# Transposing the normalised tokens of a routing stage with VectorE's block transposes

## The chip, the cores and the metric

The kernel runs on one core of a Trainium2 chip. Five engines work side by side and meet at semaphores: TensorE (PE in the profile; PEld is its loading of weights), VectorE (DVE), ScalarE (ACT), GpSimd (POOL) and SyncE (SP), which issues transfers. The metric is the device time of one execution in microseconds (us), the median of several runs; less is better.

## The reference, cut to what matters

The whole program is a cross-attention over a window of keys, followed by a mixture of 32 experts of which each token uses 8. In the part that the change touches, the attention's output is multiplied by `W_o` and added to `x`, each token is normalised, and the normalised token is multiplied by the gate's matrix to choose its experts:

```python
x = x + _L0_xattn_ref(_layernorm(x, axis=-1), ctx_2048, ...)   # ends with: return out @ W_o
...
x2d = hidden_states.reshape(T, D)            # layernorm(x): 4096 tokens x 1024
router_logits = x2d @ gate_kernel            # 1024 x 32
routing_weights = jax.nn.softmax(router_logits, axis=-1)
routing_weights, selected_experts = jax.lax.top_k(routing_weights, TOP_K)
```

A matmul on TensorE sums over partitions, so the product with the gate needs each token tile with its features on the partitions: the tile of 128 tokens x 1024 features has to be transposed.

## The kernel before, in words

The program runs four stages one after the other: compression (tiles named `a_`), attention (`b_`), projection and routing (`c_`), experts (`d_`). The change lies in `project_and_route`, the `c_` stage, which the trace shows from about 2349 to 3170 us.

That stage walks over 32 tiles `t` of 128 tokens; the middle 24 of them run in a loop whose body holds four tiles. Every engine has its own `step(t, i)`, and its program order is written out by hand:

- **SyncE** loads the attention output of tile t + 2 (`c_raw`) once tile t's was split, writes the new `x` and the normalised tile (`xn`, to `x1n` in memory) when they are ready, and loads `x` for tile t + 2.
- **ScalarE** makes the high part of tile t + 1 (`split`), copies tile t - 1's transposes from the two PSUM banks `tp` to `xnT` in two halves (`route`, L1102), takes the square root of the variance of tile t (`deviation`), and the exponentials of tile t - 1 (`weights`).
- **TensorE** multiplies tile t by the first half of `W_o` (`project(t, i, 0)`: 16 heads, three matmuls each at L60 to L62, because each operand is split in a high and a low part), then transposes `xn` of tile t - 1 into `tp` with eight matmuls against the identity (`turn`, L1164), counts expert members of tile t - 2 with two small matmuls (`counts`, L1181 and L1182), multiplies by the second half of `W_o` (`project(t, i, 1)`), and makes the logits of tile t - 1 from `xnT` and the gate (`route`, L1173).
- **VectorE** makes the low part of tile t + 1 (`split`, L67), gives places to the entries of tile t - 2 (`place_entries`, L1272 to L1286, which begins with the counts), adds the two halves of the projection to `x` (`residual`, L1219; the second half is the last thing TensorE's projection of tile t makes), normalises (`norm`, L1225 to L1238, which writes `xn`), and picks the experts of tile t - 1 (`choose`, L1245 to L1266).
- **GpSimd** scatters the entries of tile t - 2 into the table, eight indirect transfers for each tile (L1085).

There is one `xn`, one `xnT`, two `acc` banks (one for each half of the projection), two `tp` banks, and one bank each for logits and counts. Semaphores hold them apart: `xn_ok` (a tile's `xn` is written), `tp_ok` (a bank of transposes is done), `tp_out` (it was copied to `xnT`), `logit_ok` (the logits are done, so `xnT` is free). After the loop, the last tile has a `turn`, `route` and `counts` of its own, with no projection beside them. In the `d_` stage VectorE has a transpose already: one instruction for a whole gathered tile (L1636), on tokens laid out so that 32 x 32 blocks suffice.

Of the kernel before, what the change touches and what calls it, by code (L numbers as in the profile page):

```python
# [12 lines left out]
ACT = mybir.ActivationFunctionType  # L13
# [3 lines left out]
P = 128  # L17
# [13 lines left out]
LT = L // P  # L31
TT = T // P
# [4 lines left out]
BLOCK = 32  # L37
QUARTERS = P // BLOCK
# [922 lines left out]
def project_and_route(nc, x, wo_copy, W_gate, ident_in, before_in, numbers_in, outT, out, x1n, table, tile_table):  # L961
    PIECE = 2
    with ExitStack() as ctx:
# [10 lines left out]
        xn, xnT = mem.sb("xn", [P, D]), mem.sb("xnT", [P, DC, P])  # L974
# [16 lines left out]
        logit_ps, count_ps = misc[0][:, 0:E], misc[1][:, 0:2 * E]  # L991

        names = ("consts_in", "wo_hi", "wo_lo", "split_hi", "split_lo", "acc_ok", "x1_ok",
                 "norm_at", "var_ok", "sd_ok", "xn_ok", "xn_out", "tp_ok", "tp_out", "logit_ok",
                 "logit_out", "top_ok", "top_at_ok", "top_f_ok", "chosen_ok", "member_ok", "ntop_ok", "w8_ok", "winv_ok",
                 "entry_w", "entry_n", "count_ok", "rank_ok", "picked_ok", "place_ok", "slot_f_ok", "slot_ok", "scattered",
                 "count_out", "chain", "dve_at", "pool_at", "table_ok", "x1_out", "tile_out")
        sem = {n: mem.sem(n) for n in names}
# [19 lines left out]
        def is_first(t):  # L1018
            return isinstance(t, int) and t == 0
# [72 lines left out]
        @block.scalar  # L1092
        def _(act):
            def split(t, i):
                act.wait_ge(raw_in[i % 2], (t - i % 2) * (RAW_IN // 2) + RAW_IN)
                act.activation(oT[i % 2][0][:], raw[i % 2][:], ACT.Copy).then_inc(sem["split_hi"], 1)

            def route(t, i):

                for n in range(2):  # L1100
                    act.wait_ge(sem["tp_ok"], t * 2 + n + 1)
                    act.activation(xnT[:, n * 4:(n + 1) * 4, :], tp[n][:].rearrange("p (c q) -> p c q", q=P),  # L1102
                                   ACT.Copy).then_inc(sem["tp_out"], 1)

            def weights(t, i):
                act.wait_ge(sem["ntop_ok"], t + 1)
                act.activation(w8[:], top[:], ACT.Exp, bias=ntop[:, 0:1], accum_out=wsum[:, 0:1]).then_inc(sem["w8_ok"], 1)

            def deviation(t):
                act.wait_ge(sem["var_ok"], t + 1)  # L1110
                act.activation(sd[:], var[:], ACT.Sqrt).then_inc(sem["sd_ok"], 1)

            for g in range(GROUPS):
                act.dma_start(raw[0][:, g * GH:(g + 1) * GH, :], oT_h[0][g][:, :, 0:P]).then_inc(raw_in[0], 16)
            split(0, 0)
            for k in range(H // PIECE):
                heads = slice(k * PIECE, (k + 1) * PIECE)
                act.wait_ge(wo_in[k], 16)
                act.activation(wo[0][:, heads, :], wo[1][:, heads, :].bitcast(F32), ACT.Copy).then_inc(sem["wo_hi"], 1)

            def step(t, i):
                if not (isinstance(t, int) and t == TT - 1):
                    split(t + 1, (i + 1) % LT)
                if not is_first(t):
                    route(t - 1, (i - 1) % LT)
                deviation(t)
                if not is_first(t):
                    weights(t - 1, (i - 1) % LT)

            trips(act, step)  # L1130
            route(TT - 1, LT - 1)
            weights(TT - 1, LT - 1)

        @block.tensor
        def _(pe):

            def project_head(i, n, h):
                return split_product(pe, acc[n][:], [a[:, h, :] for a in oT[i % 2]],
                                     [a[:, h, n * BANK:(n + 1) * BANK] for a in wo], h == 0, h == H - 1)

            def project_first():

                pe.wait_ge(sem["split_lo"], 1)
                for h in range(H):
                    if h % PIECE == 0:
                        pe.wait_ge(sem["wo_lo"], h // PIECE + 1)
                    for n in range(2):
                        mm = project_head(0, n, h)
                        if h == H - 1:
                            mm.then_inc(sem["acc_ok"], 1)  # L1150

            def project(t, i, n):
                pe.wait_ge(sem["split_lo"], t + 1)
                pe.wait_ge(sem["x1_ok"], t * 2 - 2 + n + 1)
                for h in range(H):
                    mm = project_head(i, n, h)
                mm.then_inc(sem["acc_ok"], 1)

            def turn(t):
                pe.wait_ge(sem["xn_ok"], t + 1)  # L1160
                if not is_first(t):
                    pe.wait_ge(sem["tp_out"], t * 2)
                for c in range(DC):
                    mm = pe.transpose(tp[c // 4][:, c % 4 * P:(c % 4 + 1) * P], xn[:, c * P:(c + 1) * P], ident[:])  # L1164
                    if c % 4 == 3:
                        mm.then_inc(sem["tp_ok"], 1)

            def route(t):
                pe.wait_ge(sem["tp_out"], t * 2 + 2)
                if not is_first(t):  # L1170
                    pe.wait_ge(sem["logit_out"], t)
                for c in range(DC):
                    mm = pe.matmul(logit_ps, xnT[:, c, :], gate[:, c, :], start=(c == 0), stop=(c == DC - 1))  # L1173
                mm.then_inc(sem["logit_ok"], 1)

            def counts(t, i):

                pe.wait_ge(sem["member_ok"], t + 1)
                if not is_first(t):
                    pe.wait_ge(sem["count_out"], t)  # L1180
                pe.matmul(count_ps[:, 0:E], before[:], member[i % 2][:], start=True, stop=True)  # L1181
                pe.matmul(count_ps[:, E:2 * E], ones[:], member[i % 2][:], start=True, stop=True,  # L1182
                          skip_group_check=True).then_inc(sem["count_ok"], 1)

            def step(t, i):
                if is_first(t):
                    project_first()
                    pe.wait_ge(sem["consts_in"], (4 + DC) * 16)
                    pe.wait_ge(sem["pool_at"], 2)
                    return  # L1190
                project(t, i, 0)
                turn(t - 1)
                if not (isinstance(t, int) and t == 1):
                    counts(t - 2, (i - 2) % LT)
                project(t, i, 1)
                route(t - 1)

            trips(pe, step)
            counts(TT - 2, LT - 2)
            turn(TT - 1)  # L1200
            route(TT - 1)
            counts(TT - 1, LT - 1)

        @block.vector
        def _(dve):
            dve.memset(count[:], 0.0).then_inc(sem["dve_at"], 1)

            def split(t, i):
                dve.wait_ge(sem["split_hi"], t + 1)
                low_part(dve, oT[i % 2][1][:], raw[i % 2][:], oT[i % 2][0][:]).then_inc(sem["split_lo"], 1)  # L1210
# [10 lines left out]
            def norm(t, i):  # L1221
                buf = x1[i % 2]
                dve.wait_ge(sem["x1_ok"], t * 2 + 2)
                for n in range(2):
                    o = dve.bn_stats(stats[:, n, :], buf[:, n * BANK:(n + 1) * BANK])  # L1225
                o.then_inc(sem["norm_at"], 1)
                dve.wait_ge(sem["norm_at"], t * 3 + 1)
                dve.sem_inc(sem["dve_at"], 1)
                dve.bn_aggr(mv[:], stats[:].rearrange("p a s -> p (a s)")).then_inc(sem["norm_at"], 1)
                dve.wait_ge(sem["norm_at"], t * 3 + 2)  # L1230
                dve.tensor_scalar(var[:], mv[:, 1:2], EPS, None, ALU.add).then_inc(sem["var_ok"], 1)
                dve.wait_ge(sem["sd_ok"], t + 1)
                dve.reciprocal(rstd[:], sd[:]).then_inc(sem["norm_at"], 1)
                dve.wait_ge(sem["norm_at"], t * 3 + 3)
                if not is_first(t):
                    dve.wait_ge(sem["xn_out"], t * 16)
                    dve.wait_ge(sem["tp_ok"], t * 2)
                dve.tensor_scalar(in_order, buf[:].rearrange("p (c a j) -> p c a j", a=QUARTERS, j=BLOCK), mv[:, 0:1],  # L1238
                                  rstd[:, 0:1], ALU.subtract, ALU.mult).then_inc(sem["xn_ok"], 1)

            def choose(t, i):

# [51 lines left out]
            dve.wait_ge(sem["consts_in"], (4 + DC) * 16)  # L1294

            def step(t, i):
                if not (isinstance(t, int) and t == TT - 1):
                    split(t + 1, (i + 1) % LT)
                if not (isinstance(t, int) and t < 2):
                    place_entries(t - 2, (i - 2) % LT)  # L1300
                residual(t, i)
                norm(t, i)
                if not is_first(t):
                    choose(t - 1, (i - 1) % LT)
# [451 lines left out]
```

## Time and profile before

| | |
|---|---|
| median of 3 runs | 6745.62 us (6744.23 to 6748.0) |
| the profiled execution's own time | 6744.73 us |
| its span, first to last instruction | 6742.9 us |
| busy: PE, PEld, DVE, ACT, POOL | 97%, 86%, 52%, 38%, 31% |
| mean granted clock of TensorE | 0.99 of full speed |
| routing stage | about 2349 to 3170 us |

A share of busy time is an average over four stages; what one stage's change is worth has to be read from that stage's own rows. A TensorE instruction's duration includes its way through the array, and the next one starts before it ends: successive 128 x 512 matmuls start 0.23 us apart though each is given 0.39 us. What a TensorE instruction occupies is therefore read from start to start.

### The profile page before, as it was taken

The numbers are of one execution on the slowest core, as the hardware profiler recorded it, in microseconds if no ns is written. First come the engines' busy times: TensorE is split into PE (matmuls) and PEld (weight loads), VectorE is DVE, ScalarE is ACT, GpSimd is POOL, SyncE is SP. The second block draws the span as 40 slices with busy tenths as digits, with TensorE's granted clock in tenths as the row PEclk, the third lists the DMA queues.
The fourth block names the chain that finished last, engine by engine and source line by source line (L and its number), as shares of the span: only waits on it lengthen the run. The fifth ranks groups of instructions, "written<-read, shape, count | busy, mean of one in ns | idle before, by whom it ended". The sixth has DMA issues, their size and how long they took to land.

```text
span 6742.9 us, 117013 instructions
## 1 busy us (share of the span) xinstructions
PE 6562.7 (97%) x33628; PEld 5808.4 (86%) x33629; DVE 3518.8 (52%) x6639; ACT 2590.3 (38%) x4522; POOL 2085.7 (31%) x1999
## 2 busy tenths in 40 slices
PE   7989999999999899997999999999999999999999
PEld 6768888888888688886999999999999999999998
DVE  5657777777777643343444444444444444444443
ACT  3456666666666522222223232322223223332322
POOL 0010000100100023333445454444545545554553
PEclk9999999999999999998999999999999999999999
DMA  6442222122212233332545454555546545554553
GB/s 211 183 159 96 82 96 74 69 96 82 82 61 84 101 119 102 105 109 97 123 109 137 109 137 110 128 119 125 122 109 153 122 109 137 138 137 109 128 118 71
DMA packets 526342, 768.83 MB, mean 114 GB/s; under 512 B 217024, under 2 KB 352321, under 8 KB 526146
## 3 DMA queue, kind: packets, MB, share of 16 engines
q1 hardware_dynamic: 253218, 473.89, 20.8%
q0 software_dynamic: 110016, 292.17, 19.9%
q10 hardware_dynamic: 163040, 1.95, 1.4%
q8 instruction: 33, 0.54, 0.0%
q14 instruction: 35, 0.29, 0.0%
HBM read 527.10 MB, written 250.09 MB: 115 GB/s over the span
## 4 chain that ended last, share of the span: by engine, by line
PE 52%; DMA 0%; issue 0%; ACTq 0%; POOL 0%; DVE 0%; SPq 0%; ACT 0%; DVEq 0%; POOLq 0%
PE d_gate L61 6%; PE d_up L61 6%; PE d_gate L60 6%; PE d_gate L62 6%; PE d_up L60 6%; PE d_up L62 6%; PE d_yps L62 6%; PE d_yps L61 6%; PE d_yps L60 6%; PE d_hturn L1582 1%; DMA d_raw<-in_L_ffn_down_proj 0%; DMA out_rows<-d_y,d_slots 0%; ACTq L1505 0%; POOL d_x L1454 0%; DMA d_x<-x1n,d_rows 0%
## 5 line engine op out<-in xcount | busy, mean ns | idle before, releaser
L1454 POOL DMA_INDIRECT d_x<-x1n,d_rows x1088 | 1105.6, 1016 | 357.7 <-issue 346.7
L1464 POOL DMA_INDIRECT out_rows<-d_y,d_slots x272 | 478.5, 1759 | 1440.6 <-issue 1045.1
L60 PE MATMUL d_gate<-d_w_hi,d_xT_hi 128*128 128x384 f32 x2176 | 759.3, 349 | 44.2 <-DVE d_xT_lo L67 43.2
L61 PE MATMUL d_gate<-d_w_lo,d_xT_hi 128*128 128x384 f32 x2176 | 739.1, 340 | 0.0
L61 PE MATMUL d_up<-d_w_lo,d_xT_hi 128*128 128x384 f32 x2176 | 737.1, 339 | 0.0
L62 PE MATMUL d_gate<-d_w_hi,d_xT_lo 128*128 128x384 f32 x2176 | 736.5, 338 | 0.0
L60 PE MATMUL d_up<-d_w_hi,d_xT_hi 128*128 128x384 f32 x2176 | 735.2, 338 | 0.0
L62 PE MATMUL d_up<-d_w_hi,d_xT_lo 128*128 128x384 f32 x2176 | 734.9, 338 | 0.0
L1513 ACT ACTIVATE d_xT_hi<-d_turned 128x512 fp32r<-128x512 f32 x544 | 313.9, 624 | 944.8 <-PE d_up L62 835.4
L60 PE MATMUL d_yps<-d_w_hi,d_hT_hi 128*128 128x512 f32 x1632 | 644.3, 395 | 2.1 <-DVE d_hT_lo L67 2.1
L62 PE MATMUL d_yps<-d_w_hi,d_hT_lo 128*128 128x512 f32 x1632 | 645.1, 395 | 0.0
L61 PE MATMUL d_yps<-d_w_lo,d_hT_hi 128*128 128x512 f32 x1632 | 644.4, 395 | 0.0
L1679 DVE TENSOR_TENSOR d_inner<-d_silu,d_up 128x384 f32<-128x384 f32 x272 | 150.5, 553 | 904.6 <-PE d_up L62 798.0
L778 ACT ACTIVATE b_probs<-b_probs,b_nmax 128x512 f32<-128x512 f32 x512 | 371.0, 725 | 369.1 <-DVE b_nmax L847 367.2
L1538 ACT ACTIVATE d_silu<-d_gate 128x384 f32<-128x384 f32 x272 | 133.7, 492 | 962.7 <-PE d_gate L62 962.7
L1636 DVE STREAM_TRANSPOSE d_turned<-d_x 128x1024 f32<-128x1024 f32 x272 | 338.4, 1244 | 297.4 <-issue 279.8
L1650 DVE TENSOR_SCALAR d_y<-d_yps,d_slots 128x512 f32<-128x512 f32 x272 | 204.1, 750 | 541.5 <-PE d_yps L62 535.1
L60 PEld LDWEIGHTS d_gate<-d_w_hi,d_xT_hi 128*128 128x128 f32 x2176 | 411.2, 189 | 44.9 <-DVE d_xT_lo L67 41.7
L60 PE MATMUL c_acc<-c_wo_hi,c_oT_hi 128*128 128x512 f32 x1024 | 405.7, 396 | 22.4 <-DVE c_wo_lo L67 22.2
L1085 POOL DMA_INDIRECT table<-c_entry,c_slot x256 | 247.7, 967 | 552.7 <-DVE c_slot L1284 477.0
L847 DVE CUSTOM_DVE_ANT_0 b_probs<-b_scores,b_mask 128x512 f32<-128x512 f32 x512 | 350.7, 685 | 127.3 <-PE b_scores L693 124.5
L61 PEld LDWEIGHTS d_gate<-d_w_lo,d_xT_hi 128*128 128x128 f32 x2176 | 411.3, 189 | 0.0
(239 smaller groups left out, 14877.6 us busy)
## 6 DMA issues: line engine op xcount, KB each, us to landing
d_raw<-in_L_ffn_gate_proj SPq DMA_DIRECT2D x64, 768.0 KB, 5.8
d_raw<-in_L_ffn_up_proj SPq DMA_DIRECT2D x64, 768.0 KB, 6.4
d_raw<-in_L_ffn_down_proj SPq DMA_DIRECT2D x64, 768.0 KB
outT<-b_out SPq DMA_DIRECT2D x129, 256.0 KB, 2.0
c_raw<-outT SPq DMA_DIRECT2D x124, 256.0 KB, 5.0
b_qc_hi<-qcT_hi SPq DMA_DIRECT2D x32, 768.0 KB, 4.3
b_qc_lo<-qcT_lo SPq DMA_DIRECT2D x32, 768.0 KB, 5.8
d_tokens<-table ACTq DMA_DIRECT2D x1088, 0.5 KB
```

Source lines behind the costliest of these rows:

```text
L60: pe.matmul(out, lhsT_hi, rhs_hi, start=start, stop=False)
L61: pe.matmul(out, lhsT_hi, rhs_lo, start=False, stop=False)
L62: return pe.matmul(out, lhsT_lo, rhs_hi, start=False, stop=stop)
L778: act.activation(probs[i][:, t, :], probs[i][:, t, :], ACT.Exp, bias=nmax[:, i, t:t + 1], scale=-1.0, accum_out=rsum[:, i, t:t + 1]).then_ ...
L847: dve.tensor_tensor_reduce(probs[i][:, t, :], s_ps[t % SB][:], mask[odd][:, t, :], -SCALE, 3e38, ALU.add, ALU.min, nmax[:, i, t:t + 1]).th ...
L1085: pool.indirect_dma_start(table, bass.IndirectOffsetOnAxis(slot[i % 2][:, k:k + 1].bitcast(U32), 0), entry[i % 2][:, k, :], None).then_inc ...
L1454: pool.indirect_dma_start(xg[i % 2][:, n, :], None, x1n.rearrange("t (a d) -> (t a) d", a=QUARTERS), bass.IndirectOffsetOnAxis(rows[i][:, ...
L1464: pool.indirect_dma_start(out, bass.IndirectOffsetOnAxis(slots[i][:, 0:1].bitcast(U32), 0), y[i % 2][:], None, compute_op=ALU.add).then_in ...
L1513: act.activation(xT[0][:, half, :], turned[:, half, :], ACT.Copy).then_inc(x_hi, 1)
L1636: dve.transpose(turned[:].rearrange("p c (n q) -> p c n q", q=BLOCK), xg[i % 2][:].rearrange("p n (c j) -> p c n j", j=BLOCK)).then_inc(x_ ...
L1650: dve.tensor_scalar(y[i % 2][:, BANK:D], y_ps[1][:], slots[i][:, 1:2].bitcast(F32), None, ALU.mult).then_inc(y1_out, 1)
L1679: dve.tensor_tensor(inner[:], silu[:], u_ps[:, 0:M], ALU.mult).then_inc(inner_ok, 1)
```

## The change

TensorE's `turn(t - 1)` goes out of its step, and so does ScalarE's copy `route(t - 1, ...)` out of its own. VectorE's step gains `turn(t - 1)` as its first act: 16 `transpose` instructions on blocks of 32 partitions x 8 x 32 elements, each from one quarter of `xn`'s partitions to one quarter of `xnT`'s; the last raises `turned_ok`. It waits for `xn_ok` of that tile and for `logit_ok` of the tile before it. TensorE's logits now wait for `turned_ok`. `norm` no longer waits for `tp_ok`. The last tile keeps the old way (`turn_last`, `route_last`). The semaphore `tp_out` is gone from the list of names and `turned_ok` is new.

```diff
--- before.py
+++ after.py
...
@@ -1095,12 +1095,12 @@
                 act.wait_ge(raw_in[i % 2], (t - i % 2) * (RAW_IN // 2) + RAW_IN)
                 act.activation(oT[i % 2][0][:], raw[i % 2][:], ACT.Copy).then_inc(sem["split_hi"], 1)
 
-            def route(t, i):
+            def route_last():
 
                 for n in range(2):
-                    act.wait_ge(sem["tp_ok"], t * 2 + n + 1)
+                    act.wait_ge(sem["tp_ok"], n + 1)
                     act.activation(xnT[:, n * 4:(n + 1) * 4, :], tp[n][:].rearrange("p (c q) -> p c q", q=P),
-                                   ACT.Copy).then_inc(sem["tp_out"], 1)
+                                   ACT.Copy).then_inc(sem["turned_ok"], 1)
 
             def weights(t, i):
                 act.wait_ge(sem["ntop_ok"], t + 1)
@@ -1121,14 +1121,12 @@
             def step(t, i):
                 if not (isinstance(t, int) and t == TT - 1):
                     split(t + 1, (i + 1) % LT)
-                if not is_first(t):
-                    route(t - 1, (i - 1) % LT)
                 deviation(t)
                 if not is_first(t):
                     weights(t - 1, (i - 1) % LT)
 
             trips(act, step)
-            route(TT - 1, LT - 1)
+            route_last()
             weights(TT - 1, LT - 1)
 
         @block.tensor
@@ -1156,17 +1154,18 @@
                     mm = project_head(i, n, h)
                 mm.then_inc(sem["acc_ok"], 1)
 
-            def turn(t):
-                pe.wait_ge(sem["xn_ok"], t + 1)
-                if not is_first(t):
-                    pe.wait_ge(sem["tp_out"], t * 2)
+            def turn_last():
+                pe.wait_ge(sem["xn_ok"], TT)
                 for c in range(DC):
                     mm = pe.transpose(tp[c // 4][:, c % 4 * P:(c % 4 + 1) * P], xn[:, c * P:(c + 1) * P], ident[:])
                     if c % 4 == 3:
                         mm.then_inc(sem["tp_ok"], 1)
 
             def route(t):
-                pe.wait_ge(sem["tp_out"], t * 2 + 2)
+                if isinstance(t, int) and t == TT - 1:
+                    pe.wait_ge(sem["turned_ok"], TT + 1)
+                else:
+                    pe.wait_ge(sem["turned_ok"], t + 1)
                 if not is_first(t):
                     pe.wait_ge(sem["logit_out"], t)
                 for c in range(DC):
@@ -1189,7 +1188,6 @@
                     pe.wait_ge(sem["pool_at"], 2)
                     return
                 project(t, i, 0)
-                turn(t - 1)
                 if not (isinstance(t, int) and t == 1):
                     counts(t - 2, (i - 2) % LT)
                 project(t, i, 1)
@@ -1197,7 +1195,7 @@
 
             trips(pe, step)
             counts(TT - 2, LT - 2)
-            turn(TT - 1)
+            turn_last()
             route(TT - 1)
             counts(TT - 1, LT - 1)
 
@@ -1234,9 +1232,19 @@
                 dve.wait_ge(sem["norm_at"], t * 3 + 3)
                 if not is_first(t):
                     dve.wait_ge(sem["xn_out"], t * 16)
-                    dve.wait_ge(sem["tp_ok"], t * 2)
                 dve.tensor_scalar(in_order, buf[:].rearrange("p (c a j) -> p c a j", a=QUARTERS, j=BLOCK), mv[:, 0:1],
                                   rstd[:, 0:1], ALU.subtract, ALU.mult).then_inc(sem["xn_ok"], 1)
+
+            def turn(t):
+                dve.wait_ge(sem["xn_ok"], t + 1)
+                if not is_first(t):
+                    dve.wait_ge(sem["logit_ok"], t)
+                blocks = xn[:].rearrange("p (c q) -> p c q", q=P)
+                for a in range(QUARTERS):
+                    for j in range(QUARTERS):
+                        last = dve.transpose(xnT[j * BLOCK:(j + 1) * BLOCK, :, a * BLOCK:(a + 1) * BLOCK],
+                                             blocks[a * BLOCK:(a + 1) * BLOCK, :, j * BLOCK:(j + 1) * BLOCK])
+                last.then_inc(sem["turned_ok"], 1)
 
             def choose(t, i):
 
@@ -1294,6 +1302,8 @@
             dve.wait_ge(sem["consts_in"], (4 + DC) * 16)
 
             def step(t, i):
+                if not is_first(t):
+                    turn(t - 1)
                 if not (isinstance(t, int) and t == TT - 1):
                     split(t + 1, (i + 1) % LT)
                 if not (isinstance(t, int) and t < 2):
```

## Rows read from the trace of the kernel before

**Rows 1.** The page, part 1: busy us (share of span) xinstructions by engine.

```profile
PE 6562.7 (97%) x33628; PEld 5808.4 (86%) x33629; DVE 3518.8 (52%) x6639; ACT 2590.3 (38%) x4522; POOL 2085.7 (31%) x1999
```

**Rows 2.** Windows, routing stage: us, engines' busy us (xinstructions), PE clock, DMA share, GB/s.

```profile
2500.00:2600.00 100.00, 100.00 (x496) 84.33 (x495) 41.16 (x112) 25.79 (x33) 30.93 (x32) 1.00 0.36 110
```

**Rows 3.** Timeline of TensorE around tile 5's transposes: start us, us, operation.

```profile
2507.01 0.40 PE L62 MATMUL c_acc<-c_wo_hi,c_oT_lo 128*128 128x512 f32 x1
2507.25 1.04 PE L1164 MATMUL c_tp<-c_ident,c_xn 128*128 128x128 f32 x8
2508.12 0.18 PE L1181 MATMUL c_misc<-c_member,c_before 128*128 128x32 bf16 x1
2508.15 0.18 PE L1182 MATMUL c_misc<-c_member,c_ones 128*128 128x32 bf16 x1
2508.17 0.48 PE L60 MATMUL c_acc<-c_wo_hi,c_oT_hi 128*128 128x512 f32 x1
2508.49 0.40 PE L61 MATMUL c_acc<-c_wo_lo,c_oT_hi 128*128 128x512 f32 x1
```

**Rows 4.** Timeline of TensorE, one tile later, the same place.

```profile
2531.88 1.04 PE L1164 MATMUL c_tp<-c_ident,c_xn 128*128 128x128 f32 x8
```

**Rows 5.** Timeline of TensorE, tile 0: transposes with no counting matmuls behind.

```profile
2384.02 0.39 PE L62 MATMUL c_acc<-c_wo_hi,c_oT_lo 128*128 128x512 f32 x1
2384.25 1.03 PE L1164 MATMUL c_tp<-c_ident,c_xn 128*128 128x128 f32 x8
...
2385.36 0.40 PE L61 MATMUL c_acc<-c_wo_lo,c_oT_hi 128*128 128x512 f32 x1
```

**Rows 6.** Groups by line, whole run: busy us, mean ns of one, idle before.

```profile
L1636 DVE STREAM_TRANSPOSE d_turned<-d_x 128x1024 f32<-128x1024 f32 x272 | 338.4, 1244 | 297.4 <-issue 279.8 <-DMA d_x<-x1n,d_rows 17.3
...
L1102 ACT ACTIVATE c_xnT<-c_tp 128x512 f32<-128x512 f32 x64 | 34.9, 595 | 201.2 <-PE c_tp L1164 201.2
...
L1164 PE MATMUL c_tp<-c_ident,c_xn 128*128 128x128 f32 x256 | 34.1, 277 | 0.0
...
L1275 DVE TENSOR_TENSOR c_picked<-c_chosen,c_rank 128x256 f32<-128x256 f32 x32 | 13.3, 416 | 0.0
```

**Rows 7.** Timeline of VectorE, the step around it, with idle before each.

```profile
2501.05 0.23 DVE L1266 TENSOR_SCALAR c_entry<-c_w,c_winv 128x8 f32<-128x8 f32 x1
2501.62 2.29 DVE L67 TENSOR_TENSOR c_oT_lo<-c_raw,c_oT_hi 128x2048 fp32r<-128x2048 f32 x1 [0.35 <-ACT c_oT_hi L1096]
2508.36 0.19 DVE L1272 TENSOR_TENSOR c_rank<-c_misc,c_count 128x32 f32<-128x32 f32 x1 [4.45 <-PE c_misc L1182]
...
2510.09 0.69 DVE L1219 TENSOR_TENSOR c_x<-c_x,c_acc 128x512 f32<-128x512 f32 x1
2519.35 0.69 DVE L1219 TENSOR_TENSOR c_x<-c_x,c_acc 128x512 f32<-128x512 f32 x1 [8.57 <-PE c_acc L62]
```

**Rows 8.** Timeline of GpSimd, the scatters of one tile: first and last of eight.

```profile
2510.81 0.97 POOL L1085 DMA_INDIRECT table<-c_entry,c_slot  x1 [14.76 <-DVE c_slot L1284]
...
2519.72 0.96 POOL L1085 DMA_INDIRECT table<-c_entry,c_slot  x1 [0.30 <-issue]
```

**Rows 9.** Timeline of TensorE: starts before tile 5's transposes and after its logits.

```profile
2502.48 0.39 PE L60 MATMUL c_acc<-c_wo_hi,c_oT_hi 128*128 128x512 f32 x1
...
2506.56 0.39 PE L60 MATMUL c_acc<-c_wo_hi,c_oT_hi 128*128 128x512 f32 x1
...
2520.85 0.48 PE L60 MATMUL c_acc<-c_wo_hi,c_oT_hi 128*128 128x512 f32 x1
2521.17 0.39 PE L61 MATMUL c_acc<-c_wo_lo,c_oT_hi 128*128 128x512 f32 x1
...
2523.70 0.39 PE L60 MATMUL c_acc<-c_wo_hi,c_oT_hi 128*128 128x512 f32 x1
```

**Rows 10.** Timeline of VectorE, expert stage, a transpose with no idle before it.

```profile
3345.55 0.55 DVE L67 TENSOR_TENSOR d_hT_lo<-d_hturn,d_hT_hi 128x384 fp32r<-128x384 f32 x1
3346.01 1.24 DVE L1636 STREAM_TRANSPOSE d_turned<-d_x 128x1024 f32<-128x1024 f32 x1
```

More of the change, by code:

```diff
@@ L993, in project_and_route @@
         names = ("consts_in", "wo_hi", "wo_lo", "split_hi", "split_lo", "acc_ok", "x1_ok",
-                 "norm_at", "var_ok", "sd_ok", "xn_ok", "xn_out", "tp_ok", "tp_out", "logit_ok",
+                 "norm_at", "var_ok", "sd_ok", "xn_ok", "xn_out", "turned_ok", "tp_ok", "logit_ok",
                  "logit_out", "top_ok", "top_at_ok", "top_f_ok", "chosen_ok", "member_ok", "ntop_ok", "w8_ok", "winv_ok",
```

## The prediction

> **What bounds the kernel now.** I read the page's shares first, then the stage's windows, then the timelines of TensorE and VectorE side by side over one tile. TensorE is busy 97% of the span and VectorE 52% [rows 1], but that is a mean over four stages. In the routing stage the windows show TensorE busy for the whole of every 100 us at the full granted clock, and VectorE for some 41 us of 100 [rows 2]. (The row shown is one of seven alike, from 2400 to 3100.) The timeline says the same from start to start: the transposes of tile 5 begin at 2507.25 and those of tile 6 at 2531.88 [rows 3, 4], so a tile takes 24.63 us, and nothing stands between TensorE's instructions in it. TensorE sets the pace of this stage. The others wait for it: in the same tile VectorE sits idle 0.35 us before its split, 4.45 us before the counts, and 8.57 us before the second half of the residual [rows 7]; ScalarE's copies waited 201.2 us for the transposes in all [rows 6]. So whatever TensorE no longer issues in the middle of this stage should shorten it, if VectorE's new work fits in its idle time and nobody on TensorE's way comes to wait for VectorE.
>
> **What is removed from TensorE.** 31 of the 32 tiles lose their eight transposes (the last keeps them). Their duration is 277 ns each [rows 6], but they are pipelined, so I count from start to start. In tile 5 the first starts at 2507.25 and the next instruction, the first counting matmul, at 2508.12: 0.87 us for eight, 0.11 us each [rows 3]. The other way to see it: from the L62 matmul in front (2507.01) to the first L61 behind (2508.49) is 1.48 us with transposes and counts. Tile 0, which has no counts behind its transposes, takes 2385.36 - 2384.02 = 1.34 us for the same stretch [rows 5]. With neither it would be two starts of 0.23, some 0.45 us. So the transposes are worth at most 1.48 - 0.45 = 1.03 us, if the counts, too, vanished behind the projection. At the low end, the counts' first weights no longer load behind a transpose and show some 0.1 us (the span of the counts themselves up to the next L61, 2508.12 to 2508.49, less one start of 0.23, is 0.14): 0.77 us. I take the direct reading, 0.87, because the same instructions stand on both sides of it: a 512-wide matmul covers the loading of the counts' weights as a transpose did. 31 x 0.87 = 27.0 us; the bounds are 31 x 0.77 = 23.9 and 31 x 1.03 = 31.9.
>
> The Trainium skill ("TensorE: Matmul & The Clock Gate", Part 4: PE-mode transpose) gives about 275 ns for a transpose in a kernel's context, and a saving counted by that price would be 68 us. The rows have the same figure as a duration, and show that it is not what one occupies.
>
> **What is removed from ScalarE.** Two copies of 595 ns for each of these tiles [rows 6]. ScalarE waited for them and nobody on the path waited for ScalarE there; I price this at nothing.
>
> **What is added to VectorE.** 16 block transposes for each tile, 256 elements on each of 32 partitions. The trace has no such shape; the bounds come from neighbours. The one transposing row, 128 x 1024, takes 1244 ns for 1024 elements [rows 6], so a quarter of it is 311 ns: 16 x 0.31 = 5.0 us if they queue without loss. A VectorE instruction with 256 elements in each partition takes 416 ns in this stage [rows 6], fixed part included: 16 x 0.42 = 6.7 us. I take 6.7, as each instruction writes another quarter than the one before and I see no row that shows such ones overlapping. The far bound is 1.24 us each, 19.9 us a tile, if the price hung on the instruction and not on its size.
>
> **Where that goes.** The idle time ahead of VectorE's work is 0.35 + 4.45 + 8.57 = 13.4 us a tile; the tile gets 0.87 shorter, so 12.5 us are there for 16 instructions, and VectorE sets the pace only from 0.78 us each. With 6.7 us the step runs: choice of tile 4 ends at 2501.28, transposes to 2508.0, split (2.3 us) to 2510.3, places (1.7 us, from 2508.36 to 2510.09 today) to 2512.0, first residual to 2512.7, and then 5.7 us are left until the second residual's matmuls end near 2518.5 [rows 7].
>
> **Who waits behind them.** The two waits that the transposes bring, for `xn_ok` and `logit_ok`, are met: VectorE itself wrote `xn` a step earlier and has already read the logits in question. Queued behind them on VectorE are four things. The split's low part ends some 6.4 us later than today's 2503.9; TensorE wants it at the next tile's first half, 2520.85 today [rows 9], about 2520 then, so 9 us remain. The load of raw data that waits for the split belongs to a later step of SyncE and is issued after the `xn` write as before. The places come 1.9 us later, and GpSimd with its eight scatters, from 2510.81 to 2520.7 after 14.76 us of idle [rows 8]; that has room. The first residual ends 1.9 us later and releases TensorE's next first half, with 7 us to spare. The logits, which now wait for the transposes, come after the second half, 10 us behind them. If that cover were gone, each microsecond beyond it would cost 31 us. The tail of the stage keeps the old instructions; I price it at nothing.
>
> **The sum.** Against the profiled execution: 6744.73 - 27.0 = 6717.7 us (span 6742.9 - 27.0 = 6715.9, and 1.8 us around it). The median lies 0.9 us above that execution, which gives 6718.6; I say 6718. That is 0.4% less; about 0.2%, 13.5 us, is what a measurement of this kernel can tell from no change.
>
> **The rivals.**
>
> *VectorE becomes the bound: slower.* If a block transpose costs as much as the whole-tile one, 1.24 us, VectorE needs 24.63 - 13.37 + 19.9 = 31.2 us a tile, 6.5 more than today's tile: 31 x 6.5 = 203 us, some 6948 us. For it speaks that the transposes of the expert stage have 297.4 us of idle in front of them, 279.8 of it put down to issue [rows 6], about 1 us for each of 272; if that were a price of the instruction, it would be far over the 0.78 us from which this rival decides. Against it: one of them starts at 3346.01, while the instruction before it runs from 3345.55 for 0.55 us [rows 10]; it had no such gap, so the gap looks like that stage's register work. And all other 256-element rows here lie near 0.42 us. The Trainium skill ("VectorE: DVE Perf Modes", the section on the trn2 errata and Rules for kernel authors) speaks against the change on this side: it puts a fixed cost on every small VectorE instruction, advises tiles of 512 elements or more, and would leave a 128 x 128 transpose to TensorE. The trace agrees that 256 elements cost more than a quarter of 1024 (0.42 against 0.31 us), but the idle time covers it. Chance 0.06.
>
> *Part of it given back.* Some stretches of TensorE run a little slower while other engines work: from 2521.17 to 2523.70 eleven matmuls start 0.230 us apart where eighteen from 2502.48 to 2506.56 start 0.227 us apart [rows 9]. If VectorE's transposes did that over 6.7 us, some 30 matmuls, it would cost 0.1 us a tile, 3 us in all: about 6721. A loss of twice to four times that, by a mechanism that I don't see in these rows, would end between 6721 and 6731. Chance of a gain that small but over 13.5 us: 0.09.
>
> *Nothing comes of it.* TensorE's freed time becomes a wait, for the split or a residual, of at least 0.43 us a tile. The margins above, 7 and 9 us, speak against it. About 6745, within 0.2%. Chance 0.05.
>
> *The whole duration is saved.* If a transpose held TensorE for its 277 ns, 31 x 8 x 0.277 = 68.7 us would go: 6676. The starts in [rows 3] exclude that nearly: the eight and both counts fit into 0.92 us. The price of the page named above is this case. Chance 0.02.
>
> **How the numbers follow.** The forecast, with its bounds 23.9 to 31.9, has 0.78, and gives 6713 to 6721. The range adds 2 us below for the spread between executions and reaches to 6727 above, into the case of part given back; what is left out (a smaller gain, none, slower, the full duration) is under 2 in 10. Faster by over 0.2%: 0.78 + 0.09 + 0.02 = 0.89; within 0.2%: 0.05; slower: 0.06.
>
> **What would show it.** TensorE's timeline should have counts right behind the first half's last L62, with the stretch from that L62 to the next L61 near 0.61 us, and tiles 23.76 us apart. VectorE's should show 16 transposes at the head of the step at 0.31 to 0.45 us each, idle time before the counts gone, and some 5 to 7 us of idle left before the second residual; ScalarE's L1102 only at the end. I am wrong if the transposes take over 0.78 us each, or if TensorE shows idle time with a releaser on VectorE in this stage.

## The result, and the profile after

| | before | after |
|---|---|---|
| median of 6 runs | 6744.08 us (6743.53 to 6748.0) | 6717.96 us (6715.83 to 6721.46) |
| the profiled execution | 6744.73 us, span 6742.9 | 6718.16 us, span 6716.5 |
| ratio after to before | | 0.9961, 95% interval 0.995 to 0.9973 |

The change took 26.1 us between the medians and 26.6 us between the profiled executions; 27.0 was forecast, and 6718 us for the time.

The page, part 1, of the kernel after: busy us (share of the span) xinstructions, beside [rows 1].

```profile
PE 6536.2 (97%) x33380; PEld 5777.3 (86%) x33381; DVE 3727.0 (55%) x7135; ACT 2557.3 (38%) x4460; POOL 2098.5 (31%) x1999
```

TensorE has 248 instructions less, 31 x 8, and 26.5 us less busy time. VectorE has 496 more, 31 x 16, and 208 us more. A shorter time with more busy engines: the work went from the engine that sets the pace to one that had idle time.

The timeline of TensorE after, around the same place in two tiles, beside [rows 3, 4]:

```profile
2503.44 0.39 PE L62 MATMUL c_acc<-c_wo_hi,c_oT_lo 128*128 128x512 f32 x1
2503.67 0.19 PE L1180 MATMUL c_misc<-c_member,c_before 128*128 128x32 bf16 x1
2503.70 0.18 PE L1181 MATMUL c_misc<-c_member,c_ones 128*128 128x32 bf16 x1
2503.73 0.48 PE L60 MATMUL c_acc<-c_wo_hi,c_oT_hi 128*128 128x512 f32 x1
2504.05 0.40 PE L61 MATMUL c_acc<-c_wo_lo,c_oT_hi 128*128 128x512 f32 x1
...
2527.43 0.19 PE L1180 MATMUL c_misc<-c_member,c_before 128*128 128x32 bf16 x1
```

The counts follow the L62 matmul after 0.23 us, as the transposes did before, and the stretch from that L62 to the next L61 is 0.61 us where it was 1.48. From one tile's counts to the next one's is 23.76 us, where it was 24.63.

The timeline of VectorE after, the step of the same stretch, beside [rows 7]:

```profile
2497.41 0.23 DVE L1274 TENSOR_SCALAR c_entry<-c_w,c_winv 128x8 f32<-128x8 f32 x1
2497.54 7.17 DVE L1245 STREAM_TRANSPOSE c_xnT<-c_xn 32x256 f32<-32x256 f32 x16
2504.75 2.29 DVE L67 TENSOR_TENSOR c_oT_lo<-c_raw,c_oT_hi 128x2048 fp32r<-128x2048 f32 x1
2506.96 0.18 DVE L1280 TENSOR_TENSOR c_rank<-c_misc,c_count 128x32 f32<-128x32 f32 x1
...
2508.67 0.69 DVE L1217 TENSOR_TENSOR c_x<-c_x,c_acc 128x512 f32<-128x512 f32 x1
2514.91 0.69 DVE L1217 TENSOR_TENSOR c_x<-c_x,c_acc 128x512 f32<-128x512 f32 x1 [5.55 <-PE c_acc L62]
```

The sixteen transposes take 7.17 us in a row. The two idle times of 0.35 and 4.45 us are gone, and the 8.57 us in front of the second residual have become 5.55. The windows of the stage (us, busy us of PE, PEld, DVE, ACT, POOL, granted clock, DMA share, GB/s), beside [rows 2], show that TensorE still waits for nobody:

```profile
2500.00:2600.00 100.00, 100.00 (x480) 83.00 (x480) 72.19 (x184) 19.95 (x24) 32.06 (x32) 1.00 0.40 119
```

### The profile page after: what moved, and what is told of

Read it like the earlier page. It is cut to its first block, busy times and chain, and to the rows that moved or that the text cites. A ratio compares the mean times of both kernels' runs of the same rounds, so it can differ in the third digit from the quotient of the medians.

```text
span 6716.5 us, 116860 instructions
## 1 busy us (share of the span) xinstructions
PE 6536.2 (97%) x33380; PEld 5777.3 (86%) x33381; DVE 3727.0 (55%) x7135; ACT 2557.3 (38%) x4460; POOL 2098.5 (31%) x1999
## 4 chain that ended last, share of the span: by engine, by line
PE 52%; DMA 0%; issue 0%; ACTq 0%; POOL 0%; DVE 0%; SPq 0%; ACT 0%; DVEq 0%; POOLq 0%
PE d_gate L61 6%; PE d_up L61 6%; PE d_gate L60 6%; PE d_gate L62 6%; PE d_up L62 6%; PE d_up L60 6%; PE d_yps L62 6%; PE d_yps L61 6%; PE d_yps L60 6%; PE d_hturn L1592 1%; DMA d_raw<-in_L_ffn_down_proj 0%; DMA out_rows<-d_y,d_slots 0%; ACTq L1515 0%; POOL d_x L1464 0%; DMA d_tokens<-table 0%
## 5 line engine op out<-in xcount | busy, mean ns | idle before, releaser
L61 PE MATMUL d_gate<-d_w_lo,d_xT_hi 128*128 128x384 f32 x2176 | 738.6, 339 | 0.0
L61 PE MATMUL d_up<-d_w_lo,d_xT_hi 128*128 128x384 f32 x2176 | 736.5, 338 | 0.0
L62 PE MATMUL d_gate<-d_w_hi,d_xT_lo 128*128 128x384 f32 x2176 | 736.2, 338 | 0.0
L62 PE MATMUL d_up<-d_w_hi,d_xT_lo 128*128 128x384 f32 x2176 | 734.5, 338 | 0.0
L62 PE MATMUL d_yps<-d_w_hi,d_hT_lo 128*128 128x512 f32 x1632 | 644.0, 395 | 0.0
L61 PE MATMUL d_yps<-d_w_lo,d_hT_hi 128*128 128x512 f32 x1632 | 643.4, 394 | 0.0
L61 PEld LDWEIGHTS d_gate<-d_w_lo,d_xT_hi 128*128 128x128 f32 x2176 | 411.2, 189 | 0.0
```

Source lines behind the costliest of these rows:

```text
L61: pe.matmul(out, lhsT_hi, rhs_lo, start=False, stop=False)
L62: return pe.matmul(out, lhsT_lo, rhs_hi, start=False, stop=stop)
```

## The experiments

All of them start from the changed kernel; times are medians, and differences are taken to its 6718.0 us.

### TensorE's transposes given back as dead work

```diff
...
                 project(t, i, 0)
+                turn_beside(t - 1)
...
```

(`turn_beside` makes the eight transposes into `tp`. `norm` waits for them, and nobody copies them to `xnT`.)

> TensorE gets its eight transposes of each tile back as dead work: they are written to the two banks and nobody copies them; VectorE's sixteen stay and are the ones that are used. Theory (the gain is what TensorE's transposes occupied from start to start, 0.87 us in each of 31 tiles, and nothing else): the whole gain goes, 6718 + 27 = 6745 us, tiles 24.63 us apart again, although ScalarE is still free of its copies. Rival (part of the gain came from ScalarE's freed copies, or from VectorE no longer waiting for TensorE's transposes): it stays between 6718 and 6735.

Measured: 6744.9 us, ratio to the kernel before 0.9999 (0.999 to 1.0009). The timeline of TensorE shows the transposes back in their place, 24.62 us apart:

```profile
2486.33 1.04 PE L1160 MATMUL c_tp<-c_ident,c_xn 128*128 128x128 f32 x8
2487.21 0.18 PE L1186 MATMUL c_misc<-c_member,c_before 128*128 128x32 bf16 x1
...
2510.95 1.04 PE L1160 MATMUL c_tp<-c_ident,c_xn 128*128 128x128 f32 x8
```

So TensorE's starts are the whole gain, within the 0.1% that the interval leaves open. ScalarE's copies, absent here, were worth nothing, and VectorE's sixteen transposes cost nothing.

### How much VectorE may take on: 24 and 32 transposes a tile

```diff
...
+                for out, a, j in [(spare, n // 4, n % 4) for n in range(8)] + [(xnT, n // 4, n % 4) for n in range(16)]:
...
```

(with `range(16)` in the first list for 32; each is the same block transpose.)

> As with twice, but only eight of the sixteen are repeated: 24 transposes, 10.75 us, which leaves some 1.95 us of idle before the second residual. Theory: the same time as the changed kernel, 6718 us within 3, and about 2 us of idle left. Rival (each microsecond that VectorE works costs TensorE something, by slower starts or later places): 3.6 us more work a tile would show, at least some us in 31 tiles.

> VectorE makes its sixteen block transposes twice in every tile, first into a spare tile, then into the real one. Sixteen took 7.17 us and 5.55 us of idle stood before the second residual, so 32 need 1.62 us more than there is. Theory (VectorE's work is free only up to its idle time, 12.7 us for the transposes in all): VectorE sets the pace, a tile of 23.76 + 1.62 = 25.4 us, 31 x 1.62 = 50 us more, about 6768 us, and the idle before the second residual is gone. Rival (something else absorbs or adds: the idle is not what protects): 6718 us, or far above 6768.

Measured with 24: 6717.4 us, ratio 0.9959 (0.9945 to 0.9972), no difference from the changed kernel. The timeline of its VectorE has 1.94 us of idle left, as expected:

```profile
2499.44 7.19 DVE L1244 STREAM_TRANSPOSE c_xnT<-c_xn 32x256 f32<-32x256 f32 x16
2510.59 0.69 DVE L1217 TENSOR_TENSOR c_x<-c_x,c_acc 128x512 f32<-128x512 f32 x1
2513.21 0.69 DVE L1217 TENSOR_TENSOR c_x<-c_x,c_acc 128x512 f32<-128x512 f32 x1 [1.94 <-PE c_acc L62]
```

Measured with 32: 6809.6 us, ratio 1.0094 (1.0079 to 1.011), 92 us more than the changed kernel where 50 were expected. The direction was right and the size was not. VectorE's timeline shows why. Both residuals follow each other without idle, as they should, but one step in four begins with a gap:

```profile
2510.01 7.18 DVE L1244 STREAM_TRANSPOSE c_xnT<-c_xn 32x256 f32<-32x256 f32 x16
...
2521.15 1.29 DVE L1217 TENSOR_TENSOR c_x<-c_x,c_acc 128x512 f32<-128x512 f32 x2
...
2563.61 7.18 DVE L1244 STREAM_TRANSPOSE c_spare<-c_xn 32x256 f32<-32x256 f32 x16 [9.86 <-issue]
...
2673.63 6.72 DVE L1244 STREAM_TRANSPOSE c_spare<-c_xn 32x256 f32<-32x256 f32 x15 [8.38 <-issue]
...
2783.22 7.18 DVE L1244 STREAM_TRANSPOSE c_spare<-c_xn 32x256 f32<-32x256 f32 x16 [7.89 <-issue]
...
2892.88 7.18 DVE L1244 STREAM_TRANSPOSE c_spare<-c_xn 32x256 f32<-32x256 f32 x16 [8.15 <-issue]
...
3003.47 7.18 DVE L1244 STREAM_TRANSPOSE c_spare<-c_xn 32x256 f32<-32x256 f32 x16 [8.89 <-issue]
```

The five gaps stand about 110 us apart, four tiles: the restarts of VectorE's loop, whose body holds four tiles. They sum to 43.2 us, which with the expected 50 makes 93. With 24 transposes the same five restarts have 0.2 us at most (engine line waited for: us in total, times, longest us):

```profile
DVE c_spare L1244 <- issue: 1.0, 5, 0.2
```

VectorE's queue for instructions (packets, MB, share of the DMA engines) had this row before and after the change and here:

```profile
q14 instruction: 35, 0.29, 0.0%
```

```profile
q14 instruction: 36, 0.29, 0.0%
```

```profile
q14 instruction: 62, 0.51, 0.0%
```

Counted in the programs without the semaphore instructions that stand by themselves, the body has 142 instructions in the kernel before, 207 in the changed one, 239 with 24 transposes and 271 with 32. Counted in the compiled programs, with every instruction of VectorE's stream, these are 162, 226, 258 and 290. The text goes on with the first count, as the expectations do. That q14 is VectorE's is inferred: it is the queue whose packets grew with this body.

### The same 32 in pairs

```diff
...
+                for out, a, j in [(o, n // 4, n % 4) for n in range(16) for o in (spare, xnT)]:
...
```

> Again 32 transposes in every tile, but in pairs: each block goes to the spare tile and straight after it to the same quarter of the real one, so that the second of a pair reads and writes the same quarters as the first. Theory (a block transpose waits for the one before it to finish only when it changes the quarter that it reads or writes; sixteen in a row started 0.448 us apart with 436 ns each, so they did not overlap): the second of a pair starts about 0.27 to 0.34 us after the first, all 32 take about 12 us, below the 12.7 us that are there, and the time stays near 6718 us. Rival (every block transpose occupies its 0.448 us whatever its neighbours): 14.3 us, 6768 us as with twice. The Trainium skill, VectorE: DVE Perf Modes, section Two Vector instructions with no wait between them, has such a rule: an instruction that writes another quadrant than the one before is held until all earlier ones have finished.

Measured: 6763.9 us, ratio 1.0027 (1.0017 to 1.0037), 46 us more. Taken by its time, this was the rival's; VectorE's timeline says otherwise:

```profile
2499.99 0.44 DVE L1244 STREAM_TRANSPOSE c_spare<-c_xn 32x256 f32<-32x256 f32 x1
2500.36 0.40 DVE L1244 STREAM_TRANSPOSE c_xnT<-c_xn 32x256 f32<-32x256 f32 x1
2500.77 0.43 DVE L1244 STREAM_TRANSPOSE c_spare<-c_xn 32x256 f32<-32x256 f32 x1
...
2515.01 0.69 DVE L1217 TENSOR_TENSOR c_x<-c_x,c_acc 128x512 f32<-128x512 f32 x1 [0.27 <-PE c_acc L62]
...
2554.20 0.43 DVE L1244 STREAM_TRANSPOSE c_spare<-c_xn 32x256 f32<-32x256 f32 x1 [8.94 <-issue]
```

The second of a pair starts 0.37 us after the first, before that one's 0.44 us are over, and the next pair 0.41 us later, when it has ended. That is less overlap than expected, but the 32 take 12.4 us instead of 14.3, and 0.27 us of idle are left. The loss is the gap at the restarts again.

### A shorter loop for VectorE

```diff
...
+        def trips_by_two(eng, step):
...
+            with eng.Fori(LT // 2, (TT - LT) // 2) as b:
+                for i in range(2):
+                    step(b * 2 + i, i)
...
-            trips(dve, step)
+            trips_by_two(dve, step)
...
```

(Two tiles in a body, for VectorE alone; once with the 32 transposes of e2_twice, once with the pairs of e4_pairs.)

> As e2_twice, but VectorE alone loops over two tiles at a time where it looped over four, so its loop's body has 138 instructions where it had 271. e2_twice ended at 6809.6 us, 42 us above what was expected of it, and VectorE stood idle 7.9 to 9.9 us, put down to issue, at five of the loop's restarts. Theory (two prices stand in e2_twice: 1.62 us a tile because VectorE's work doesn't fit, and a restart of a loop whose body is too long): the gaps fall to some tenths of a microsecond, and the time to 6718 + 50 = 6768 us, up to 6772 for the eleven short restarts. Rival (the gap belongs to the restart itself, or to the amount of VectorE's work): with twice as many restarts it stays at 6810 us or grows to some 6850.

> As e4_pairs, with VectorE's loop over two tiles at a time. There the 32 transposes took 12.4 us, less than the 12.7 us that are free, and the time was still 6764 us, with gaps of 8.5 to 9.1 us at five restarts. Theory: without the long body the whole loss goes, 6718 to 6724 us, although VectorE does 32 transposes in every tile. Rival (VectorE at the limit of its idle time costs TensorE by itself): it stays above 6740.

Measured: 6771.4 us (ratio 1.0042, 1.0027 to 1.0057) and 6717.9 us (0.996, 0.9945 to 0.9976). Both theories held. The waits of VectorE in the first have the restarts at 0.4 us at most:

```profile
DVE c_spare L1254 <- issue: 4.5, 12, 0.4
```

So e2_twice had two prices. One is VectorE's work beyond its idle time: 6771.4 - 6718.0 = 53 us, of which 4.5 us are the short restarts of the row above, as VectorE sets the pace here; some 49 us are left for 1.62 us a tile. The other is the gap at the restarts, 6809.6 - 6771.4 = 38 us; the five long gaps less the short ones, 43.2 - 4.5, are 39 us. And 32 transposes that fit, 12.4 us, cost nothing at all. The body starts at the same place of VectorE's program in both pairs of runs, so with this start the length of the body decides.

### A long body without the work

```diff
...
                 last.then_inc(sem["turned_ok"], 1)
+                for n in range(16):
+                    dve.memset(spare[:, n:n + 1], 0.0)
...
```

(`range(12)` and `range(13)` in the two runs behind it.)

> The changed kernel, with sixteen tiny writes (one element in each partition, to a spare tile) behind the transposes of every tile: about 1 us more work for VectorE, well within its 5.5 us, but a loop body of 271 instructions, as long as that of e2_twice. Theory (the length alone brings the gap): gaps of 8 to 10 us at five restarts; the first residual of such a tile then ends at about 9.7 us later than now, 2 to 3 us after TensorE wants it, so 5 times that, 10 to 16 us: 6728 to 6736 us. Rival (the gap comes from the transposes): no gap, 6718 us within 3. The Trainium skill, Runtime: NRT & Kernel Launch, section Instruction fetch mechanics, describes such a cost: a taken branch to code that is no longer held has to be fetched first.

> As e7_long_body, with twelve tiny writes behind the transposes of a tile in place of sixteen: a loop body of 255 instructions. So far bodies of 142, 207 and 239 instructions restarted without a gap of more than 0.5 us, and those of 271 with 8 to 10 us. Theory (the length decides, somewhere between 239 and 271, and the rest does not matter): this run tells on which side of 255 it lies. If the bound is 256, as blocks of 256 would have it, there is no gap and the time is 6718 us within 3; if it lies below, gaps of 8 to 10 us and about 6736 us. The Trainium skill, Runtime: NRT & Kernel Launch, section Instruction fetch mechanics, gives blocks of 256 instructions, two of them held for an engine such as this.

> The same with thirteen tiny writes: a loop body of 259 instructions, four more than e9_body_255. If the bound is 256: gaps of 8 to 10 us at five restarts, about 6736 us, with four instructions more than a kernel at 6718 us. If it lies higher: no gap, 6718 us within 3.

Measured with 271 instructions: 6736.0 us (ratio 0.9987, 0.9978 to 0.9996), 18 us more than the changed kernel, with almost no work added. VectorE's timeline, and behind it TensorE's:

```profile
2550.95 7.18 DVE L1245 STREAM_TRANSPOSE c_xnT<-c_xn 32x256 f32<-32x256 f32 x16 [8.55 <-issue]
2558.20 0.22 DVE L1249 MEMSET c_spare<- 128x1 f32 x16
```

```profile
2563.09 0.80 PE L60 MATMUL c_acc<-c_wo_hi,c_oT_hi 128*128 128x512 f32 x1 [1.74 <-DVE c_x L1217]
```

The windows around that place:

```profile
2545.00:2563.00 18.00, 16.35 (x82) 13.54 (x81) 11.61 (x43) 0.00 (x0) 0.00 (x0) 1.00 0.20 58
2563.00:2570.00 7.00, 6.91 (x24) 5.58 (x25) 5.96 (x20) 3.72 (x6) 5.40 (x6) 0.77 0.49 156
2570.00:2590.00 20.00, 20.00 (x99) 16.69 (x98) 13.71 (x48) 1.81 (x3) 9.11 (x10) 1.00 0.37 103
```

A gap of 8.6 us is more than the 7 us by which the first residual was ahead of TensorE, so TensorE waits: 9.3 us in five places. Behind such a wait its granted clock was 0.77 over 7 us, a mix of the two levels, 1.2 and 2.4 GHz; an estimate from that row is (1 - 0.77) x 7 = 1.6 us more for each, 8 in all; over the 7 us behind each of the other four waits it was 0.76. 9.3 + 8 is 17 us, beside 18 between the medians and 15 between the two profiled executions.

With 255 and 259 instructions the time was 6720.1 and 6718.6 us (ratios 0.9962 and 0.9961), which is no loss that these runs can tell, and yet both have the gaps. Rows of the first, VectorE's timeline, TensorE's waits and the window behind one of these waits:

```profile
2552.75 7.18 DVE L1245 STREAM_TRANSPOSE c_xnT<-c_xn 32x256 f32<-32x256 f32 x16 [7.27 <-issue]
...
2838.21 1.78 DVE L1245 STREAM_TRANSPOSE c_xnT<-c_xn 32x256 f32<-32x256 f32 x4 [5.68 <-issue]
```

```profile
PE c_acc L60 <- DVE c_x L1217: 1.4, 3, 0.5
```

```profile
2564.80:2571.80 7.00, 6.94 (x30) 5.74 (x31) 5.96 (x20) 3.76 (x6) 5.43 (x6) 1.00 0.43 153
```

The second's waits of VectorE:

```profile
DVE c_xnT L1245 <- issue: 29.4, 5, 6.5
```

Neither expectation came out whole. 255 instructions have the gap, but of 5.7 to 7.3 us and not of 8 to 10, and the time is that of a body without it; with 259 the five gaps are 5.2 to 6.5 us, shorter than with 255. They don't cost time because 7 us is just what VectorE is ahead; in the first run three small waits of 1.4 us in all are what comes through, and behind them the clock stayed at 1.00. A bound at 256 is not tested by this pair: compiled, the two bodies have 274 and 278 instructions, both above it. Nor is such a bound shown, as the body with 24 transposes has 258 and no gap.

In this stage the gap begins between 239 and 255 instructions by the first count, and grew to 8 to 10 us at 271. But length alone does not make it. The attention stage has a VectorE loop with a longer body, 278 instructions by the first count and 310 compiled, and in its 15 passes it restarts 14 times without a gap. The row stands in the waits of the kernel before and of the changed one alike:

```profile
DVE b_probs L847 <- issue: 2.8, 14, 0.2
```

So the place of the body in VectorE's program, or what stands in it, matters as well. No run moved a body without changing its length, so which of the two it is stays open.

### The last tile on VectorE as well

```diff
...
             trips(dve, step)
+            turn(TT - 1)
             place_entries(TT - 2, LT - 2)
...
```

(The calls of `turn_last` on TensorE and `route_last` on ScalarE are gone.)

> The last tile's transposes go to VectorE as well; TensorE and ScalarE keep none. There is no projection beside them there. Theory (a block transpose is free only beside TensorE's work): about 7.2 us of VectorE stand where some 2 us of TensorE and 1.2 us of ScalarE stood in the chain, partly beside the places of the tile before, so 3 to 5 us more, 6721 to 6723 us, seen in the timeline of the stage's end. Rival: no difference, 6718 us, if the end waits for something else.

Measured: 6726.1 us (ratio 0.9973, 0.9962 to 0.9984). The stage's end on VectorE, here and in the changed kernel:

```profile
3112.69 0.58 DVE L1262 TENSOR_REDUCE c_member<-c_chosen 128x32 bf16<-128x256 f32 x1
3113.59 7.17 DVE L1240 STREAM_TRANSPOSE c_xnT<-c_xn 32x256 f32<-32x256 f32 x16
...
3124.48 0.19 DVE L1248 COPY c_logits<-c_misc 128x32 f32<-128x32 f32 x1 [2.01 <-PE c_misc L1168]
```

```profile
3114.24 0.58 DVE L1267 TENSOR_REDUCE c_member<-c_chosen 128x32 bf16<-128x256 f32 x1
...
3121.25 0.19 DVE L1253 COPY c_logits<-c_misc 128x32 f32<-128x32 f32 x1 [4.42 <-PE c_misc L1172]
```

From the members of tile 30 to the logits of tile 31 is 11.8 us here and 7.0 in the changed kernel, 4.8 more, as expected. The two profiled executions, from which these rows are, differ by 5.5 us. The medians differ by 8; the other 3 are not explained by these rows. Where nothing on TensorE covers them, the block transposes are the dearer way.

## Why the prediction was right, and where it was not

- **What bounds the stage, and what is removed.** 0.87 us a tile from start to start. The tile went from 24.63 to 23.76 us, and the dead transposes of e1_both_turn brought back the whole gain. The bounds 0.77 and 1.03 were not needed: the counts kept their price and no more. That 6718 is the measured median to a tenth of a microsecond is luck: the sum put the median before 0.9 us above its profiled execution, six runs have it 0.65 below, and the runs of the changed kernel spread over 5.6 us. What the runs confirm is a saving of 26 to 27 us.
- **The whole duration as the saving** fell, as the rows had it: 248 durations would have been 68.7 us, and 26.1 were saved.
- **ScalarE's copies at nothing.** Shown by e1_both_turn.
- **VectorE's price was 7% too low.** 6.7 us were taken from the row with 256 elements, 416 ns; it is 7.17 us, sixteen starts of 0.448 us, each later than the 436 ns of the one before. It was hidden, so it changed nothing; 5.55 us of idle were left where 5.7 had been forecast.
- **The point from which VectorE decides.** 12.5 us for the transposes, said the prediction. The changed kernel's rows have 7.17 + 5.55 = 12.7. 10.75 us (e3) and 12.4 us (e6) cost nothing, 14.3 us (e5) cost 53. "Each microsecond beyond it would cost 31 us" held: 49 us for 1.62 us is 30, when the short restarts are left out.
- **The gap in front of the expert stage's transposes** was set aside as that stage's register work. The block transposes here had no such gap inside a body, so it is no price of the instruction.
- **The margins.** The 7 us for the first residual are confirmed: gaps up to 7.3 us cost almost nothing, and those of 8.5 to 8.9 us made TensorE wait 1.7 to 2.1.
- **What the prediction left out.** It priced the added instructions by their running time alone. Sixteen more a tile also lengthen the body of VectorE's loop, from 142 to 207 instructions, and at this place that has a price of its own, absent with 32 instructions more and there with 48 more. The changed kernel shows 0.35 to 0.39 us at its restarts. No rival named this; with a body some sixty instructions longer (e7_long_body) the forecast would have lacked a term of 18 us. That the changed kernel stays short of it is luck too, as the prediction did not look.

## What to carry to other kernels

Read what a TensorE instruction is worth from start to start, between the instructions that will stay, and check the other engine's room as idle time in front of its own waits: here the two gave the saving within a microsecond. Work moved to an engine with idle time is free up to that idle time and costs its full excess in each pass beyond it. When instructions are added inside a loop, look at the idle time in front of the first instruction of a pass: in this stage each restart of a body of 255 to 271 instructions cost VectorE 5 to 10 us, which the profile puts down to issue, and a body of half the tiles took that away. It is no rule by length, as a body of 278 in the attention stage had nothing of the kind.

## What the runs showed of the hardware that was not expected

- **A long loop body can restart slowly.** With bodies of 142 to 239 instructions in the routing stage VectorE's restart took 0.5 us or less; with 255 to 271 it took 5 to 10 us, and the packets of the instruction queue went from 36 to 62. The attention stage's body of 278 took 0.2 us. The Trainium skill (Runtime: NRT & Kernel Launch, Instruction fetch mechanics) says that a taken branch to code no longer held has to fetch it first. The trace agrees with that, as the packets grew just where the gaps are. The Trainium skill (Runtime: NRT & Kernel Launch, Instruction fetch mechanics) gives blocks of 256 instructions, two of them held for an engine such as VectorE. As an estimate from that figure, counting through VectorE's compiled instructions, block borders can be placed so that each body named here that had no gap, the attention stage's too, lies within two blocks, and each with a gap reaches into a third; no run tests where the borders are.
- **Block transposes overlapped only when the quarter stayed the same.** In a row of sixteen that change the written quarter each time they start 0.448 us apart and, at 436 ns each, don't overlap; two that read and write the same quarters start 0.37 us apart. The Trainium skill (VectorE: DVE Perf Modes, Two Vector instructions with no wait between them) holds an instruction whose output starts in another quadrant until all earlier ones have finished, and the trace agrees; the gain of avoiding it was 0.08 us of 0.45.
- **A wait of TensorE of 1.7 to 2.1 us cost about twice its length; behind one of 0.4 to 0.5 us the clock did not fall.** After 1.7 us of waiting the granted clock was 0.77 over the next 7 us (e7_long_body), and after 0.4 us of waiting it was 1.00 (e9_body_255).
